# Cross-attention's order on ScalarE, one pass of statistics for two norms, and the ends of the gate stage

### What does this kernel compute?

```python
x = _layernorm(x + autocorrelation(x))
x = _layernorm(x + cross_attention(x, ctx_1024))     # norm A
# inside the last block:
x = x + _msa(_layernorm(x, ln1_w, ln1_b), w_qkv, w_proj)   # norm B, directly on norm A's result
z = _layernorm(x, ln2_w, ln2_b)
logits = z @ gate_w + gate_b
x = x + expert[argmax(logits)](z)
# then a last _layernorm(x + that block's result)
```

### What does the change do?

In cross-attention ScalarE makes the exponentials before it takes the queries; the turns of the first batch's tiles for the projections are split in two halves, with their copies spread over two slots. One pass of statistics gives two factors: for norm A, and for both norms at once. ScalarE and VectorE write only the doubly normalised tiles for the projections; X itself is normalised by GpSimd in attention slots 4 to 19, four tiles at a time. In the projections the turns move between the units, the values have PSUM banks of their own, the parts four buffers, and VectorE copies the values. The gate's weights and the tables are loaded in the middle of self-attention; the gate turns two groups ahead, and takes its last group in two halves.

```diff
 # cross_attention, ScalarE, one slot
+                if n < NT:
+                    act.wait_ge(shifted, n + 1)
+                    act.activation(pr[:, n % 2, :, :], pr[:, n % 2, :, :], ACT.Exp,
+                                   scale=float(DK) ** -0.5).then_inc(probs, 1)
                 for p in queries:
                     take(p, ps[7])
                 c, k = close_stat_of(n - GT - 1)
                 if c is not None:
                     close(c, k)
-                if n < NT:
-                    act.wait_ge(shifted, n + 1)
-                    act.activation(pr[:, n % 2, :, :], pr[:, n % 2, :, :], ACT.Exp,
-                                   scale=float(DK) ** -0.5).then_inc(probs, 1)
+                if n == NT:
+                    act.wait_ge(t["qkv_in"], 48)
+                    for k in range(KT):
+                        take_tiles_next(0, k)
...
 # cross_attention, TensorE (the halves were one loop at n == NT, behind project)
+                if n == NT:
+                    pe.wait_ge(x_done, TPB)
+                    pe.wait_ge(shifted, NT)
+                    turn_next(0)
...
                 if n == NT:
+                    turn_next(1)
...
+def pair_variances(dve, t, first, count):
+    tiles = slice(first, first + count)
+    dve.tensor_scalar(t["x_var"][:, 0, tiles], t["x_mv"][:, tiles, 1], EPS, None, ALU.add)
+    return dve.tensor_scalar(t["x_var"][:, 1, tiles], t["x_mv"][:, tiles, 1], 1.0 + EPS, EPS * EPS, ALU.mult, ALU.add)
+def pair_power(pool, t, first, count):
+    tiles = slice(first, first + count)
+    return pool.tensor_tensor(t["x_rstd"][:, :, tiles], t["x_var"][:, :, tiles],
+                              t["neg_half"][:, 0:2 * count].rearrange("p (a n) -> p a n", a=2), ALU.pow)
...
 # project_and_attend, GpSimd, called in slots 4 to 19
+            def norm_rows(j):
+                c = j // 2
+                tiles = X[:, 4 * c:4 * c + 4, :]
+                if j == 0:
+                    pool.wait_ge(xs_done, B - 2)
+                if j % 2 == 0:
+                    by, op = x_mv[:, 4 * c:4 * c + 4, 0], ALU.subtract
+                else:
+                    pool.wait_ge(x_steps, j)
+                    by, op = x_rstd[:, 0, 4 * c:4 * c + 4], ALU.mult
+                pool.tensor_tensor(tiles, tiles, by.unsqueeze(2).broadcast_to([P, 4, D]), op).then_inc(x_steps, 1)
...
 # project_and_attend, TensorE
             for b in range(B - 1):
                 for u in range(U):
+                    if u == 2:
+                        turn_tiles(b + 1)
                     unit(b, u, 0)
                     unit(b, u, 1)
-                turn_tiles(b + 1)
                 for i in range(TPB):
                     values(b, i)
...
 # project_and_attend, VectorE
             for b in range(B - 1):
-                if b > 0:
-                    first_half(b, 0)
-                    second_half(b, 0)
-                    norm(b, 0)
                 remainder(b, 0)
-                first_half(b, 1)
-                second_half(b, 1)
+                if b == 0:
+                    steps = Chain(dve, dve_steps)
+                    row_stats(dve, steps, X[:, (B - 1) * TPB:B * TPB, :], stats, spare, TPB)
...
                 remainder(b, 1)
-                norm(b, 1)
+                if b + 2 < B:
+                    norm(b + 2, 0)
                 remainder(b, 2)
+                if b + 2 < B:
+                    norm(b + 2, TPB // 2)
                 remainder(b, 3)
+                take_values(b, 0)
+                take_values(b, 1)
...
 # project_and_attend, SyncE: the gate's loads
+                if s == HEADS // 2:
+                    for name in ("w_proj", "gate_w"):
...
 # gate, TensorE
             turn(0)
-            stay_awake(pe, ident, ps[7], 5)
-            pe.wait_ge(w_in, 16 * len(loads))
-            for g in range(NG + 2):
...
+            turn(1)
+            stay_awake(pe, ident, ps[7], 4)
+            for g in range(NG):
+                project(g)
+                if g + 2 < NG:
+                    turn(g + 2)
+                if 0 <= g - 2 and g < LAST:
+                    score(g - 2)
+                if 0 <= g - 1:
+                    turn_normed(g - 1)
+            score(LAST - 2)
+            stay_awake(pe, ident, ps[7], 11)
+            turn_normed(LAST, 0, HG)
+            turn_normed(LAST, HG, HG)
+            score(LAST - 1)
+            score(LAST, 0, HG)
+            score(LAST, HG, HG)
+            stay_awake(pe, ident, ps[7], 4)
...
 # gate, VectorE, the last groups
+            residual(LAST, 0)
+            norm(LAST - 1)
+            statistics_of_half(0)
+            residual(LAST, 1)
+            statistics_of_half(1)
+            norm(LAST, 0, HG)
+            take_logits(LAST - 2)
+            norm(LAST, HG, HG)
+            twice(LAST, 0), twice(LAST, 1)
+            take_logits(LAST - 1)
+            take_logits(LAST)
```

More of the change, by code:

```diff
@@ L261, in unit @@
                     need(pe, xT_copied, 4 * (b - 1) + 2 * h + 2 if b else 0)
[L262 to L265, removed]
+                if h == 0:
+                    need(pe, rest_done, U * b + u - 1)
                 for k in range(KT):
@@ L274, in values @@
                 last = b == B - 1
[L275 to L279, removed]
+                if last:
+                    if i % 4 == 0:
+                        pe.wait_ge(rest_done, U * b + U - 1 + i // 4)
+                    if i == 6:
+                        pe.wait_ge(v_last, 1)
+                elif i % 4 == 0:
+                    pe.wait_ge(xT_copied, 4 * b + 2 * (i // 4) + 2)
+                bank = ps[(4, 5, 6, 5)[i // 2] if last else i // 2]
                 for k in range(KT):
@@ L309, in a @@
                         pe.wait_ge(q_in[i], 12 * 16 * use)
-                    if not (edge == 0 and s == 0 and k < 2):
+                    if s == 0 and k < 2:
+                        pe.wait_ge(v_copied, V_EARLY - 1 + k)
+                    else:
                         pe.wait_ge(maxed, TPB * s + k - 1)
@@ L423, in take_tiles @@
                 act.wait_ge(xT_done, 2 * (b - 1) + h + 1)
+                need(act, v_done, 2 * (b - 1))
                 for k in range(KT):
@@ L435, in middle @@
                 act.wait_ge(rest_done, U * b + u + 1)
[L436 to L465, removed]
@@ L467, in last_values @@
-            def last_values():
[L468 to L473, removed]
+                act.activation(parts[:, u, 1, :], rest[u], ACT.Identity).then_inc(mid_done, 1)
+            for b in range(B - 1):
+                high(b, 0), high(b, 1), middle(b, 0)
+                take_tiles(b + 1, 0)
+                high(b, 2), middle(b, 1), high(b, 3)
+                take_tiles(b + 1, 1)
+                middle(b, 2), middle(b, 3)
@@ new lines, in _ @@
+            for u in range(U):
+                if u >= 1:
+                    middle(B - 1, u - 1)
+                high(B - 1, u)
+            middle(B - 1, U - 1)
+            def last_values():
+                for i, (bank, first, banks) in enumerate(((4, 0, 2), (6, 4, 1), (5, 6, 1))):
+                    act.wait_ge(v_done, V_EARLY + i + 1)
+                    act.activation(v_all[:, (B - 1) * H:B * H, first:first + 2 * banks, :],
+                                   pz[:, bank:bank + banks, :].rearrange("p q (r h d) -> p h (q r) d", r=2, h=H),
+                                   ACT.Identity).then_inc(v_last, 1)
@@ L509, in _, with norm @@
         def _(dve):
[L511 to L526, removed]
+            def norm(b, first):
+                if first == 0:
+                    need(dve, xT_done, 2 * (b - 2))
+                    need(dve, rstd_done, 2 * (b - 2))
+                for n in range(first, first + TPB // 2):
+                    m = b * TPB + n
+                    tp = dve.tensor_scalar(xs[b % 2][:, n, :], X[:, m, :], x_mv[:, m, 0:1], x_rstd[:, 1, m:m + 1],
                                            ALU.subtract, ALU.mult)
[L528 to L531, removed]
+                if first > 0:
                     tp.then_inc(xs_done, 1)
@@ L1281, in close_power @@
                 pool.wait_ge(close_var, c + 1)
[L1282 to L1283 removed]
+                pair_power(pool, t, c * GT, GT).then_inc(close_rstd, 1)
             def weigh(n):
@@ L1310, in _ @@
                     close_power(c)
-            pool.wait_ge(close_var, 5)
-            pool.tensor_tensor(rstd_n[:, :], mv_n[:, :, 1], neg_half[:, :], ALU.pow).then_inc(close_rstd, 1)
+            for h in range(2):
+                pool.wait_ge(close_var, 5)
+                pair_power(pool, t, 2 * TPB + h * GT, GT)
             add_output(NT - 1)
@@ L1367, in project, with turn_next @@
                 mm.then_inc(out_done, 1)
+            def turn_next(half):
+                for i in range(4 * half, 4 * half + 4):
+                    for k in range(KT):
+                        tr = pe.transpose(ps[2 * half + k][:, i % 4 * P:(i % 4 + 1) * P],
```

(107 more changed lines are left out.)

236 lines of the change are left out of this document (115 added, 121 removed).

### What does the profiler show before the change?

The page is one execution under the profiler, slowest core; times in us unless marked ns, Lnnn a source line. Parts: engine busy times, 40 slices in busy tenths (PEclk is TensorE's granted clock), DMA queues, the critical chain, the costliest instruction groups (busy, mean ns, idle before and its releaser), DMA issues. The chain is left out here.

```text
span 1548.8 us, 44246 instructions
## 1 busy us (share of the span) xinstructions
PE 1482.4 (96%) x18228; PEld 1092.0 (71%) x18228; DVE 1108.6 (72%) x1694; ACT 887.6 (57%) x1644; POOL 440.4 (28%) x633
## 2 busy tenths in 40 slices
PE   7999999978999999999999999999998999999997
PEld 4656776644536666666666666666657889999997
DVE  5787788757679898989898989898956633333332
ACT  2323777755538888888888888888882311111111
POOL 4110677534431111111111111111111124544543
PEclk9999999989999999999999999999999999999999
DMA  6000000003331111111111111111106765565662
GB/s 206 1 21 9 13 1 2 1 1 123 138 108 36 42 36 43 36 42 36 42 36 41 37 42 36 42 36 43 35 12 186 236 222 192 196 214 190 198 213 63
DMA packets 80078, 124.05 MB, mean 80 GB/s; under 512 B 22243, under 2 KB 46949, under 8 KB 79878
## 3 DMA queue, kind: packets, MB, share of 16 engines
q1 hardware_dynamic: 74262, 105.87, 22.4%
q0 software_dynamic: 5616, 15.34, 2.7%
HBM read 94.66 MB, written 26.08 MB: 78 GB/s over the span
## 5 line engine op out<-in xcount | busy, mean ns | idle before, releaser
L566 DVE TENSOR_REDUCE sb_m_mx<-banks 128x1 f32<-128x1024 f32 x512 | 603.9, 1220 | 78.6 <-PE banks L314 70.7
L485 ACT ACTIVATE sb_m_pT<-banks 128x512 f32<-128x512 f32 x1024 | 556.5, 595 | 112.4 <-PE banks L343 100.6
L343 PE MATMUL banks<-sb_m_q,sb_m_k 99*32 99x512 bf16 x4096 | 468.3, 381 | 2.2 <-DMA sb_m_q<-sb_m_mx_parts 1.3
L314 PE MATMUL banks<-sb_m_k,sb_m_q 96*32 96x512 bf16 x4096 | 361.3, 380 | 1.3 <-DMA sb_m_k<-k_parts 0.8
L358 PE MATMUL banks<-sb_m_pT,sb_m_v 128*32 128x256 f32 x4096 | 315.3, 379 | 0.7 <-ACT sb_m_pT L485 0.7
L343 PEld LDWEIGHTS banks<-sb_m_q,sb_m_k 99*32 99x32 bf16 x4096 | 178.2, 96 | 81.8 <-ACT sb_m_pT L485 5.6
L358 PEld LDWEIGHTS banks<-sb_m_pT,sb_m_v 128*32 128x32 f32 x4096 | 175.9, 109 | 60.6 <-ACT sb_m_pT L485 1.2
L314 PEld LDWEIGHTS banks<-sb_m_k,sb_m_q 96*32 96x32 bf16 x4096 | 158.5, 96 | 77.5 <-DVE sb_m_mx L566 5.0
L235 POOL CAST sb_m_mx_parts<-sb_m_mxT 8x128 bf16<-8x128 f32 x64 | 18.1, 283 | 576.9 <-issue 565.4
L2097 ACT ACTIVATE sb_e_hT<-banks 128x512 f32<-128x512 f32 x78 | 46.6, 597 | 234.9 <-PE banks L2055 234.9
L2055 PEld LDWEIGHTS banks<-sb_e_xT,w 128*128 128x128 f32 x1248 | 145.3, 192 | 3.4 <-DVE sb_e_xT L2107 1.5
(11 more groups left out here) (258 smaller groups left out, 1967.6 us busy)
## 6 DMA issues: line engine op xcount, KB each, us to landing
w<-in_w SPq DMA_DIRECT2D x47, 1024.0 KB, 5.2
sb_m_q<-q_parts SPq DMA_DIRECT2D x384, 32.0 KB, 1.8
sb_m_k<-k_parts SPq DMA_DIRECT2D x384, 32.0 KB, 1.8
q_parts<-sb_m_parts SPq DMA_DIRECT2D x24, 256.0 KB, 2.5
k_parts<-sb_m_parts SPq DMA_DIRECT2D x24, 256.0 KB, 2.4
X<-in_x SPq DMA_DIRECT2D x4, 1024.0 KB, 10.0
x_rows<-X SPq DMA_DIRECT2D x8, 512.0 KB, 7.7
z_rows<-sb_g_zs SPq DMA_DIRECT2D x8, 512.0 KB, 4.1
```

Of the source, the lines that this page charges most:

```text
L314: mm = pe.matmul(ps[2 * (k % 2) + h][c:c + 32, :], q_s[0:R, i, k * P + c:k * P + c + 32], k_s[0:R, i, h * 512:(h + 1) * 512], start=True, ...
L343: mm = pe.matmul(ps[rotating(use)][c:c + 32, :], k_s[:, i2, m * P + c:m * P + c + 32], q_s[:, i2, h * 512:(h + 1) * 512], start=True, stop ...
L485: act.activation(pT[:, m, h * 512:(h + 1) * 512], ps[rotating(f"b{m}{h}")][:, :], ACT.Exp).then_inc(exped, 1)
L566: dve.tensor_reduce(mx[:, par % 2, k:k + 1], pz[:, 2 * (k % 2):2 * (k % 2) + 2, :].rearrange("p q n -> p (q n)"), AX.X, ALU.max).then_inc( ...
```

### How long did it take before?

| | |
|---|---|
| time, median of 3 | 1551.54 us (1546.42 to 1552.91) |
| the profiled execution's own time | 1550.76 us |
| its span | 1548.8 us |
| TensorE matmul busy | 1482.4 us (96%) |
| VectorE busy | 1108.6 us (72%) |
| ScalarE busy | 887.6 us (57%) |
| GpSimd busy | 440.4 us (28%) |
| mean granted TensorE clock | 0.988 of full speed |
| self-attention, a stretch of 520 us (560 to 1080) | TensorE busy 520.00, VectorE 466.43, GpSimd 76.78 |
| GpSimd on 128 x 1024 elements in cross-attention | 1902 ns |

### Faster or slower?

New time over old: 0.9859, so faster.

The changed kernel takes 1526.75 us (median of three runs, 1526.73 to 1530.53) after 1551.54: a ratio of 0.9859, 95% interval 0.9843 to 0.9875, or 24.8 us less.

The account below looks back on a forecast made before the run. TensorE, busy 96% of the span, sets the end, so only its waits pay: 10 + 2 + 12 + 9 = 33 us off 1551.5, about 1519; with part lost to new waits 1521 us, range 1505 to 1536.

Parts of the forecast that it names:

- cross-attention's slots: Cross-attention: exponentials fill ScalarE's 0.6 us wait for TensorE's query matmuls in 29 slots; bound 17 us, 10 taken.
- the gate's halves: Gate's end, last projection to last scores, 14.7 us: halves start statistics half a projection earlier and halve each link, about 6 us.
- the projections: Three projection batches: the wait for VectorE's second norm, stretched transposes and some 0.4 us waits go; 4 us each, 12 in all.
- Cross-attention's end: End of cross-attention, where the last weights' copy waited behind four activations: split turns give about 2 us.
- The gate's beginning: Gate's start: the first projection's 2.28 us wait for tables goes, with part of the second's; 3 us.
- The way to a slower time: GpSimd's 16 normalising operations hold up VectorE's maxima in 16 attention slots (+30), cross-attention gains nothing: about 1559 us, chance 0.02.

### Why was the prediction right, and where it was wrong?

The forecast was 1521 us, 33 us less, in a range of 1505 to 1536; measured were 1526.75, 24.8 us less. The direction and the largest stage were right, two terms of the sum were not. Those two, cross-attention's slots and the gate's halves, were given 16 of the 33 us and brought 0.9 in this execution, 4.2 at an unbroken clock. That the time still lies in the range is owed to the range, which reached 15 us above the forecast, and to the projections, which brought 4 us more than forecast.

- **The main cause: the second pass of statistics on VectorE.** The prediction gave the projections 12 us, from a turn that waited for VectorE's second norm. Measured were 15.8 (83.08 to 67.24 us). Leaving out that pass alone (with its power on GpSimd), in the kernel before, took the second batch from 27.18 to 22.39 us, the third from 27.04 to 22.97 and the program from 1552.35 to 1543.3 us. With the removed VectorE work put back into the changed kernel, two batches took 26.2 us instead of 22.4 and the program 1535.15. The prediction also credited the turns' new place between the units and the norm that is gone; neither was needed for more than 0.6 us of the third batch, since with the old place and both norms these batches took 22.39 and 22.97 us. Why the pass of 3.5 us cost 4.8 is read from the trace: it pushed VectorE's shift and norms under GpSimd's subtractions, where they took 2.08 and 3.26 us instead of 0.16 and 1.37. In the changed kernel, where values and turns share banks, the early turns are needed: with turns and norms back at the old place it took 1539.98 us.
- **The first batch had a second source.** It went from 28.86 to 22.46 us. 2.3 us of that came from the split turns ahead of it: undone alone, the granted clock fell to 0.50 and the batch took 24.75. Of the other 4.1, 3.2 were waits of TensorE in the trace before (0.44, 2.06 and 0.71 us, for VectorE's remainders and its norm ahead of the turn), which are gone, since the next batch's tiles now come finished from cross-attention; that was not run alone.
- **Cross-attention's end: predicted 2 us, measured 2.7** against the kernel before (20.09 to 17.35 us from the last slot's maximum to the projections) and 2.1 with the split turns alone undone; and the 2.3 us of clock above, which the prediction did not have.
- **Cross-attention's slots: predicted 10 us, measured 0.6** (VectorE's maxima of slot 0 to slot 31: 154.44 and 153.81 us), or 2.2 in three executions of the same slots in which the clock did not fall (152.20 to 152.21). The step that failed was to take ScalarE's 0.6 us wait for the queries, 29 times, as length of the slot. That wait was slack: it vanished and came back as a wait for the turned weights of the same engine, and slots 4 to 14 took 48.5 us with either order. It was in the closing slots, where ScalarE has more to do, that the order paid, 1.9 us against the kernel before (87.91 to 86.05), after the longer power (1.64 instead of 1.02 us, four times) had, by the trace, taken its part. The first four slots took 1.2 us more in the profiled execution, at a clock of 0.84, and 0.4 less at 1.00, so filling the pipeline cost nothing.
- **The gate's beginning: predicted 3 us, measured 3.7.** The waits for tables and for the second copy went as forecast.
- **The gate's halves: predicted 6 us, measured 0.3** (16.57 to 16.23, from the last projection's start to the end of the last scores), of which a fall of the clock took 1.6: four other executions of the same gate code, with the clock up, took 14.60, so the halves are worth 2.0. The step that failed was to halve each link of the chain. In the kernel before the clock fell there too, to 0.58 in its last fillers (1226.4 to 1230.5 us), so part of the 2.0 can be clock. By the trace VectorE had the whole last group normalised 10.4 us behind the start of the last projection before, and 9.4 after: the second half's statistics start 6.5 us behind it, later than the whole group's had (5.6), since VectorE makes the first half's ahead of them. Behind the norms TensorE still turns the halves, scores the group before and waits 0.4 us for those logits to be copied. The 22 fillers, matmuls that only keep TensorE busy, ended 1.8 us behind the norms at the lowered clock (1204.0 and 1202.2), but 0.2 where they took 2.70 us instead of 4.07, so they explain little of the missing 4. Shorter fillers were not tried.
- **The way to a slower time did not happen.** The prediction gave it a chance of 0.02, if GpSimd's new work held up VectorE's maxima in self-attention. GpSimd's 16 normalising operations took 1.89 us each, as priced, and self-attention from its first scores to the gate lasted 740.42 us before and 740.26 after: VectorE's maxima were not held up. By the groups of instructions from 440 to 660 us, the eight subtractions of the mean took 15.1 us, and the eight multiplications by the factors 15.1 as well.

### What carries over to other kernels?

A wait of an engine pays only if the engine it waits for is not itself the limit: compare slots with and without that work before counting the wait times its number. An operation on the path costs more than its length when it pushes the next one into another engine's way; here 3.5 us of statistics cost 4.8 and 4.1 us in two batches. A chain that is cut into halves does not take half the time where one engine makes both halves and other work stands between them; here its norms came 1.0 us earlier, of 10.4. A bubble ahead of a matmul stage can be paid twice: here 2.1 us of time ahead of the projections, and 2.3 more in the first batch, at a granted clock of 0.50. And a stage of some 15 us read from one execution holds that execution's clock: the gate's last group took 14.60 us in four traces and 16.2 in the two where the clock fell.

### What did the runs show of the hardware?

VectorE's 128 x 256 tensor_scalar from SBUF to SBUF was held up by GpSimd's subtraction of 128 x 1024: four took 1.37 us between two subtractions, 3.26 when they met one, and 5.00 under two of them (with the statistics put back). A scalar_tensor_tensor of 128 x 8 took 2.08 us beside such a subtraction and 0.16 without one. Its reductions out of PSUM kept 1.22 us in self-attention under GpSimd's 1.89 us operations. The Trainium skill, SBUF — State Buffer, "Who interferes with whom", says that the two share a pair of ports under an exclusive lock that a VectorE tensor_scalar can need and a tensor_reduce on this chip does not; these rows agree on both: 1.37 against 3.26 to 5.00 us for the tensor_scalar, and a mean of 1.22 us for the reductions from 440 to 660 us both before the change and after it, with GpSimd's sixteen operations of 128 x 1024 among them.
